# Regrouping the first expert layer of a Macaron block to 12, 28 and 24 tiles, and moving small steps between engines in its Mamba part

## The chip, the core and the metric

The kernel runs on one core of a Trainium2 chip. The metric is the device time of one execution in microseconds; times of whole kernels are medians over runs.

## The reference, cut to what matters

The input is 8 sequences of 1024 tokens with 128 channels, in fp32. Three parts follow one another, each behind a layer norm:

```python
x = x + 0.5 * ffn(layernorm(x))      # first expert layer
x = x + attn(layernorm(x))           # Mamba-2 block and gated MLP
x = x + 0.5 * ffn(layernorm(x))      # second expert layer, same weights

def ffn(x):                          # 8 experts, hidden 512, top 2
    scores = softmax(x @ Wg + bg)
    out_e = relu(x @ W1[e] + b1[e]) @ W2[e] + b2[e]
    top, idx = top_k(scores, 2)
    return sum(softmax(top) * out[idx])

def attn(x):
    h = mamba2(rmsnorm(x)) + x       # in-projection, convolution over 4 tokens, silu,
                                     # dt = softplus, A*dt, chunked scan, silu gate, out-projection
    hn = rmsnorm(h)
    return down(silu(gate(hn)) * up(hn)) + h
```

## The kernel before, in words

Tokens lie in 64 tiles of 128 rows, which stay on chip as X. Five engines work from queues of their own, written out by hand, and meet at semaphores: TensorE (matmuls and transposes), VectorE, ScalarE, GpSimd (also scatters and gathers through indirect DMAs) and SyncE (plain DMAs). Each engine works its instructions in the order in which they are written.

**An expert layer** goes through its tiles in three groups, `SIZES`, before (16, 28, 20) in the first layer and (24, 24, 16) in the second. The six groups are calls c = 0 to 5. Each call routes its tiles (norm, transposes at L998, logits, top 2, position of each token in the expert's list), GpSimd scatters the normed rows into a DRAM buffer `xs` (L450, two instructions a tile), and TensorE works through the list in "pairs" of 256 slots: a group of n tiles has n + 4 pairs. In a pair SyncE loads the slots (L398), TensorE transposes them (L1044), multiplies by W1 (L1060) and by W2 (L1085), and SyncE stores the rows to `ys` (L403). GpSimd gathers them back (L462), and VectorE adds them to X (L1634, L1639).

The first call of a layer routes alone, ahead of its pairs. The second does too in the first layer. The third call's transposes and logits are "riders": one rides along in each pair of the first call from pair 1 on (L1050, L1067), for two tiles each, so half the third group's size. Behind the last rider the rest of its routing runs on VectorE and ScalarE as a chain of stages, one a pair; the number of the stage is the number of the pair, counted on into the middle call, less half of the last group's size and less 1 (`since`). Stage 12 of the chain is reached at pair number 17 of that count (it writes the positions, L1557, and raises `placed`), and stage 13 raises `tiles_known`. GpSimd's order in a layer is: scatters of call 0, scatters of call 1, gathers of call 0, scatters of call 2, gathers of call 1, gathers of call 2 (in the first layer these last ones stand in the Mamba steps, four tiles a step, with their adds in VectorE's part of the step). TensorE transposes a pair's slots two pairs ahead of its down-projection, across the border of two calls too. SyncE waits for all scatters of the next call before it loads that call's first pair, ahead of the store of the fourth-last pair of this one:

```python
for u in range(TR):
    if c % GROUPS < GROUPS - 1:
        if u == 0:
            sp.wait_ge(scattered[c + 1], DMAS * 2 * SIZE[c + 1])
        slots_load(c + 1, u, u)
    slots_store(c, PAIRS[c] - TR + u, u)
```

**Mamba** is a pipeline over 16 chunks of four tiles with steps k = -1 to 17. Step k does the first half of chunk k + 1 (`ahead`: in-projection, convolution, softplus), the scan of chunk k (`now`), and the tail of chunks k - 1, k - 2 and k - 3 (`back1` to `back3`). The ramp is the first few steps, the drain the last ones, in which `ahead` and `now` are gone. GpSimd computes softplus (L509 to L526, whose last instruction writes DA) and then `decay` (L546): four heads' lower triangle times DA, one SLH buffer for each tile i of the chunk, two buffers in turn. TensorE multiplies each by a constant (L1197, the "triangle product"; the first one of a chunk stands behind products that need all four conv_silu outputs), and ScalarE takes the exponentials of the result (L795). Of the four blocks of the convolution VectorE does 0 to 2 and TensorE 3; ScalarE applies bias and silu to each (`conv_silu`, L848). In the tail VectorE makes the seed of two inverse square roots (L1845 to L1849, `seed`), GpSimd refines it in three Newton rounds (`newton`, L534 to L537) and scales the hidden rows with it (`norm_h`, L553), TensorE transposes these (`turn_h`, L1270) and multiplies by gate and up (L1281, L1285), VectorE multiplies the two (`gated`, L1866), TensorE projects down (L1291), VectorE adds into X (`finish`, L1871). GpSimd's `residual` (L559) adds X to the hidden rows.

Into the Mamba steps are woven the adds of the third group of the first layer (`add_last`, steps -1 to 3), the statistics and norms of the tiles for the second layer's calls (`norms`, `ln_root`), call 3's routing, and call 3's scatters (`SCATTERED_IN`: which tiles at which step, from step QUADS - 2 = 14 on). `norms(BEGIN[1], SIZE[1])` on VectorE stands at the end of step 0.

**The end.** Behind the last adds SyncE stores X in eight DMAs of eight tiles each.

Of the kernel before, what the change touches and what calls it, by code (L numbers as in the profile page):

```python
# [22 lines left out]
P = 128  # L23
# [5 lines left out]
SIZES = ((16, 28, 20), (24, 24, 16))  # L29
# [10 lines left out]
OUT = 8  # L40
# [81 lines left out]
def macaron(nc, x, cst, small, wmam, w1p, w2p, b2p, out):  # L122
    ctx = ExitStack()
    with ctx:
# [12 lines left out]
        xs, ys = ([of[i] for i in (0, 1, 2, 1, 3, 0)] for of in (xs_of, ys_of))  # L137
# [187 lines left out]
        SCATTERED_IN = {QUADS - 2: (0, 3), QUADS - 1: (3, 15), QUADS: (15, 19), QUADS + 1: (19, SIZE[3])}  # L325
# [42 lines left out]
        def _(sp):  # L368
# [57 lines left out]
            for t in range(0, TILES, OUT):  # L426
                sp.wait_ge(combined, TILES + t + OUT)
                sp.dma_start(out_v[:, t:t + OUT, :], X[:, t:t + OUT, :]).then_inc(s_out, DMAS)
            sp.wait_ge(s_out, DMAS * TILES // OUT)
# [3 lines left out]
        def _(pool):  # L433
# [108 lines left out]
            def decay(k, u, i):  # L542

                hold(m_da, k + 1)
                hold(m_r, QT * k + i - 1)
                pool.tensor_tensor(SLH[i % 2], rep(TRI, HEADS), bc(DA[u][:, 4 * i:4 * i + 4], P), ALU.mult  # L546
                                   ).then_inc(m_sl, 1)
# [31 lines left out]
            def step(k, u, ahead, now, roots, back2):  # L579
# [3 lines left out]
                if roots:  # L583
                    newton(k)
                if back2:
                    norm_h(k - 2, u)
# [6 lines left out]
                if k == QUADS - 2:  # L593
                    scatter(3, *SCATTERED_IN[k])
# [4 lines left out]
                if k == QUADS - 1:  # L599
                    ln_root(3, BEGIN[4], SIZE[4], 1)  # L600
                if k >= QUADS - 1:
                    scatter(3, *SCATTERED_IN[k])
                if ahead:
                    softplus_b(k + 1, v)
                    decay(k + 1, v, 0)
                    decay(k + 1, v, 1)
                    decay(k + 1, v, 2)
# [19 lines left out]
        def _(act):  # L627
# [162 lines left out]

            def exp_r(k, i):
                act.wait_ge(m_r, QT * k + i + 1)

                wait(act, m_mt, QT * (k - 1) + i + 1)
                act.activation(EX[i].rearrange("p h l -> p (h l)"), (psR, psX)[i % 2][:, :], ACT.Exp).then_inc(m_ex, 1)  # L795
# [54 lines left out]
            def step(k, u, ahead, now, back1, back2):  # L850
# [90 lines left out]
                if ahead:  # L941
                    conv_silu(n, v, 2)
# [489 lines left out]
        def _(dve):  # L1432
# [417 lines left out]

            def join(k, u):
# [35 lines left out]
            def step(k, u, ahead, now, back1, back2, back3):  # L1887
# [26 lines left out]
                if back1 or back2:  # L1914
                    seed(k)
                if back3:
# [78 lines left out]
                if second:  # L1995
                    chain(3, 11)
                if k - FIRST < SIZE[2] // GTILES:
                    add_last(2, k - FIRST)
                if k == 0:
                    norms(BEGIN[1], SIZE[1])  # L2000
                if ahead:
                    conv(n, v, 2)
# [97 lines left out]
```

## Time and profile before

| | |
|---|---|
| time, median of 3 runs | 1488.7 us (1487.14 to 1489.39) |
| the profiled execution's own time | 1486.78 us |
| its span, instructions | 1485.0 us, 32389 |
| TensorE matmul / weight load | 1277.5 us (86%) / 1078.7 us (73%) |
| VectorE | 982.1 us (66%) |
| ScalarE | 842.9 us (57%) |
| GpSimd | 780.1 us (53%) |
| TensorE's granted clock, mean | 0.956 |
| DMA | 105.77 MB, 71 GB/s |

Busy shares are means over stages. The first expert layer lasts until about 386 us, Mamba until about 1124, the second expert layer until the end. Times in the rows below are microseconds from the start of the span, which is 1.8 shorter than the time that the execution reports.

### The profile page before, as it was taken

What the parts mean: (1) busy time and instruction counts of PE and PEld (TensorE: products, weight loads), DVE (VectorE), ACT (ScalarE), POOL (GpSimd) and SP (SyncE); (2) the same over time, 40 slices, a digit from 0 to 9 for tenths busy, and PEclk for the clock granted to TensorE, in tenths of its full rate; (3) what the DMA queues carried; (4) which work ended last, traced back from release to release, by engine and by line L of the source; (5) the groups of instructions that cost most, each with busy time, mean ns of one, the idle gap of its engine ahead of it and who ended that gap; (6) DMA issues with size and microseconds to landing.
All of it is one profiled execution on the core that took longest, in us unless ns stands there. A gap on an engine that the chain in (4) does not pass through costs nothing. (4 is left out here: it accounts for less than half of the span.)

```text
span 1485.0 us, 32389 instructions
## 1 busy us (share of the span) xinstructions
PE 1277.5 (86%) x8731; PEld 1078.7 (73%) x8732; DVE 982.1 (66%) x3071; ACT 842.9 (57%) x2127; POOL 780.1 (53%) x1209
## 2 busy tenths in 40 slices
PE   4479999999776789999999999989868999998950
PEld 3469999999544566666667777657647999998950
DVE  6824564777557778888888778898516645555642
ACT  4336666666454556666667776556435666665620
POOL 0777277167354555445454333345661474774745
PEclk9999999999888899999999999999889999999985
DMA  9933344244100000000000000010001333442452
GB/s 349 354 97 113 86 124 122 81 111 122 42 15 15 10 6 15 1 1 1 1 1 1 1 1 1 2 59 10 36 27 60 92 117 101 121 123 84 120 156 69
DMA packets 120224, 105.77 MB, mean 71 GB/s; under 512 B 13584, under 2 KB 107792, under 8 KB 119568
## 3 DMA queue, kind: packets, MB, share of 16 engines
q1 hardware_dynamic: 103696, 70.49, 15.4%
q0 software_dynamic: 16384, 33.59, 7.7%
q8 instruction: 63, 1.03, 0.3%
q14 instruction: 81, 0.66, 0.2%
HBM read 49.50 MB, written 54.53 MB: 70 GB/s over the span
## 5 line engine op out<-in xcount | busy, mean ns | idle before, releaser
L462 POOL DMA_INDIRECT arena<-ys,pos x256 | 245.5, 959 | 201.5 <-DMA ys<-arena 125.4
L450 POOL DMA_INDIRECT xs<-arena,pos x256 | 247.6, 967 | 161.9 <-DVE pos L1557 84.9
L1060 PE MATMUL bank<-arena 128*128 128x128 f32 x2432 | 299.3, 277 | 2.1 <-ACT arena L678 2.1
L1085 PE MATMUL bank<-W,arena 128*128 x2432 | 298.5, 276 | 1.8 <-DVE arena L1606 1.8
L1060 PEld LDWEIGHTS bank<-arena 128*128 128x128 f32 x2432 | 286.2, 193 | 3.4 <-ACT arena L678 3.4
L1085 PEld LDWEIGHTS bank<-W,arena 128*128 128x128 f32 x2432 | 285.3, 193 | 2.3 <-issue 2.3
L1606 DVE TENSOR_SCALAR arena<-bank,arena 128x128 f32<-128x128 f32 x608 | 171.1, 344 | 155.8 <-PE bank L1060 109.4
L687 ACT ACTIVATE arena<-W 128x516 f32 x304 | 177.2, 641 | 62.7 <-ACT arena L693 37.2
L693 ACT ACTIVATE arena<-bank,arena 128x128 f32<-128x128 f32 x608 | 173.0, 375 | 2.5 <-PE bank L1060 2.5
L678 ACT ACTIVATE arena<-bank 128x256 f32<-128x256 f32 (+1 forms) x152 | 62.2, 409 | 177.1 <-PE bank L1044 146.3
L1626 DVE TENSOR_TENSOR arena<-bank,B 128x128 f32<-128x128 f32 x304 | 73.8, 284 | 68.4 <-PE bank L1085 62.6
L546 POOL TENSOR_TENSOR arena<-CST,arena 128x512 f32<-128x512 f32 x64 | 69.1, 1090 | 70.9 <-PE bank L1197 66.4
L1197 PE MATMUL bank<-arena,CST 128*128 128x512 f32 x128 | 73.1, 663 | 33.4 <-ACT arena L848 22.1
L1044 PE MATMUL bank<-CST,arena 128*128 128x128 f32 x304 | 59.8, 279 | 29.5 <-DMA arena<-xs 28.0
L1229 PEld LDWEIGHTS bank<-arena 128*128 128x128 f32 x512 | 66.7, 197 | 15.0 <-issue 9.3
L1760 DVE SCALAR_TENSOR_TENSOR arena<-arena,SMALL 128x512 f32<-128x512 f32 x96 | 75.6, 788 | 2.8 <-ACT arena L772 0.2
L1281 PE MATMUL bank<-arena,WMAM 128*128 128x512 f32 x128 | 70.1, 630 | 8.0 <-ACT arena L830 7.9
L1229 PE MATMUL bank<-arena 128*128 128x64 f32 x512 | 67.5, 277 | 10.9 <-DVE arena L1807 7.3
L830 ACT ACTIVATE arena<-bank 128x512 f32<-128x512 f32 x64 | 38.2, 596 | 67.7 <-PE bank L1281 66.6
L1866 DVE TENSOR_TENSOR arena<-bank,arena 128x512 f32<-128x512 f32 x64 | 44.1, 690 | 42.4 <-PE bank L1285 39.9
L789 ACT ACTIVATE arena<-bank 128x512 f32<-128x512 f32 x64 | 38.3, 599 | 57.6 <-PE bank L1209 57.4
L1285 PE MATMUL bank<-arena,WMAM 128*128 128x512 f32 x128 | 67.4, 609 | 2.9 <-DVE arena L1866 2.9
(265 smaller groups left out, 2385.0 us busy)
## 6 DMA issues: line engine op xcount, KB each, us to landing
arena<-xs SPq DMA_DIRECT2D x152, 128.0 KB
ys<-arena SPq DMA_DIRECT2D x152, 128.0 KB
W<-w2p SPq DMA_DIRECT2D x2, 2048.0 KB
xs<-arena SPq DMA_DIRECT2D x1, 4096.0 KB, 27.8
xs<-arena,pos POOLq DMA_INDIRECT x256, 2.4
arena<-ys,pos POOLq DMA_INDIRECT x256, 2.5
out<-X SPq DMA_DIRECT2D x8, 512.0 KB, 5.4
xs<-arena SPq DMA_DIRECT2D x1, 3584.0 KB, 35.7
```

What stands on the lines that cost most here:

```text
L450: pool.indirect_dma_start(out=xs[c], out_offset=bass.IndirectOffsetOnAxis(ap=pos[g][:, w, t:t + 1], axis=0), in_=xn_tile(c, t), in_offset= ...
L462: pool.indirect_dma_start(out=rows[:, w, :], out_offset=None, in_=ys[c], in_offset=bass.IndirectOffsetOnAxis(ap=pos[c % GROUPS][:, w, t:t ...
L687: act.activation(w1c[2 * r + a], W1[:, ds(e[a], 1), :], ACT.Copy).then_inc(w1_ready, 1)
L693: last = act.activation(Hh[par][:, h, 0:P], psHid[par][0][:, h * P:(h + 1) * P], ACT.Relu, bias=w1c[2 * r][:, HID + h:HID + h + 1])
L1060: last = pe.matmul(psHid[par][a][:, h * P:(h + 1) * P], w1c[2 * r + a][:, h * P:(h + 1) * P], xT[par][:, a * P:(a + 1) * P], start=True, s ...
L1085: last = pe.matmul(psOut[par][:, a * P:(a + 1) * P], Hh[par][:, h, a * P:(a + 1) * P], W2[:, ds(e[a], 1), h, :], start=(h == 0), stop=(h = ...
L1197: pe.matmul(R[:, :], LOW, SLH[i % 2].rearrange("p h l -> p (h l)"), start=True, stop=True).then_inc(m_r, 1)
L1229: last = pe.matmul(psY[:, h * HD:(h + 1) * HD], MT[i % 2][:, h, :], XD[i % 2][:, h * HD:(h + 1) * HD], start=False, stop=(h == HEADS - 1))
L1281: pe.matmul(psA[:, :], wm("gate")[:, b * P:(b + 1) * P], HT, start=True, stop=True).then_inc(m_ga, 1)
L1606: last = dve.tensor_scalar(Hh[par][:, h, P:2 * P], psHid[par][1][:, h * P:(h + 1) * P], w1c[2 * r + 1][:, HID + h:HID + h + 1], 0.0, ALU.a ...
L1626: last = dve.tensor_tensor(Yb[r][:, a:a + 1, :], psOut[r % 2][:, a * P:(a + 1) * P].unsqueeze(1), B2[:, ds(e[a], 1), :], ALU.add)
L1760: link(dve.scalar_tensor_tensor(CV[:, c, :], XR[u][:, b, t:t + 512], w[:, t:t + 1], CV[:, c, :], ALU.mult, ALU.add))
```

## The change

The first layer's groups become 12, 28 and 24 tiles, and the last group of the second layer uses the buffers of index 2, not 0, in DRAM. In each Mamba step the triangles 0 and 1 of the next chunk are made by ScalarE, as four copies with a scale each, ahead of its third and fourth conv_silu; GpSimd makes triangles 2 and 3. In steps 16 and 17 Newton (in nine instructions of VectorE in place of twelve of GpSimd) and `norm_h` stand on VectorE, behind the seed and ahead of `gated(k - 3, 3)`. Call 3's scatters are spread otherwise over GpSimd's queue of steps 14 to 17. VectorE's third convolution now stands ahead of `add_last`, and the norms of group 1's tiles stand in step -1 instead of step 0. The last group's tiles are stored in DMAs of four tiles, the others in DMAs of eight as before.

```diff
@@ -26,7 +26,7 @@
 NE, HID = 8, 512
 HB = HID // P
 GROUPS = 3
-SIZES = ((16, 28, 20), (24, 24, 16))
+SIZES = ((12, 28, 24), (24, 24, 16))
 FIRSTS = tuple(tuple(sum(s[:g]) for g in range(GROUPS)) for s in SIZES)
 GT = max(max(s) for s in SIZES)
 CALLS = 2 * GROUPS
@@ -134,7 +134,7 @@
 
         xs_of = [nc.dram_tensor(f"xs{i}", (PAIRS[c] * SLOTS, P), F32, kind="Internal").ap() for i, c in enumerate(STORE)]
         ys_of = [nc.dram_tensor(f"ys{i}", (PAIRS[c] * SLOTS, P), F32, kind="Internal").ap() for i, c in enumerate(STORE)]
-        xs, ys = ([of[i] for i in (0, 1, 2, 1, 3, 0)] for of in (xs_of, ys_of))
+        xs, ys = ([of[i] for i in (0, 1, 2, 1, 3, 2)] for of in (xs_of, ys_of))
         x_v = x.rearrange("b (t p) c -> p (b t) c", p=P)
         out_v = out.rearrange("b (t p) c -> p (b t) c", p=P)
 
@@ -322,7 +322,7 @@
         RIDE_AT = (1, 10)
         ROUTE_AT = 9
         CHAIN_AT = ROUTE_AT + SIZE[3] // (2 * GTILES)
-        SCATTERED_IN = {QUADS - 2: (0, 3), QUADS - 1: (3, 15), QUADS: (15, 19), QUADS + 1: (19, SIZE[3])}
+        SCATTERED_IN = {QUADS - 1: (6, 15), QUADS: (15, 20), QUADS + 1: (20, SIZE[3])}
 
         def xn_tile(c, t):
 
@@ -423,10 +423,10 @@
                                 sp.wait_ge(scattered[c + 1], DMAS * 2 * SIZE[c + 1])
                             slots_load(c + 1, u, u)
                         slots_store(c, PAIRS[c] - TR + u, u)
-            for t in range(0, TILES, OUT):
-                sp.wait_ge(combined, TILES + t + OUT)
-                sp.dma_start(out_v[:, t:t + OUT, :], X[:, t:t + OUT, :]).then_inc(s_out, DMAS)
-            sp.wait_ge(s_out, DMAS * TILES // OUT)
+            for t, n in [(t, OUT) for t in range(0, BEGIN[5], OUT)] + [(t, GTILES) for t in range(BEGIN[5], TILES, GTILES)]:
+                sp.wait_ge(combined, TILES + t + n)
+                sp.dma_start(out_v[:, t:t + n, :], X[:, t:t + n, :]).then_inc(s_out, DMAS)
+            sp.wait_ge(s_out, DMAS * (BEGIN[5] // OUT + SIZE[5] // GTILES))
 
 
         @block.gpsimd
@@ -543,6 +543,7 @@
 
                 hold(m_da, k + 1)
                 hold(m_r, QT * k + i - 1)
+                hold(m_sl, QT * k + i)
                 pool.tensor_tensor(SLH[i % 2], rep(TRI, HEADS), bc(DA[u][:, 4 * i:4 * i + 4], P), ALU.mult
                                    ).then_inc(m_sl, 1)
 
@@ -580,9 +581,11 @@
                 v = 1 - u
                 if now:
                     decay(k, u, 3)
-                if roots:
+                if k == QUADS - 2:
+                    scatter(3, 0, 1)
+                if roots and k < QUADS:
                     newton(k)
-                if back2:
+                if back2 and k < QUADS:
                     norm_h(k - 2, u)
                 if k - FIRST < SIZE[2] // GTILES:
                     gather_last(2, k - FIRST)
@@ -591,19 +594,18 @@
                 if k == ROUTE_AT - 1:
                     ln_root(2, BEGIN[3], SIZE[3], 1)
                 if k == QUADS - 2:
-                    scatter(3, *SCATTERED_IN[k])
+                    scatter(3, 1, 4)
                 if ahead:
                     softplus_a(k + 1, v)
                 if back2:
                     residual(k - 2, u)
                 if k == QUADS - 1:
+                    scatter(3, 4, 6)
                     ln_root(3, BEGIN[4], SIZE[4], 1)
                 if k >= QUADS - 1:
                     scatter(3, *SCATTERED_IN[k])
                 if ahead:
                     softplus_b(k + 1, v)
-                    decay(k + 1, v, 0)
-                    decay(k + 1, v, 1)
                     decay(k + 1, v, 2)
 
             for f in range(2):
@@ -788,6 +790,15 @@
                 wait(act, m_mt, I - 1)
                 act.activation(XT[i % 2], psX[:, :], ACT.Copy).then_inc(m_xt, 1)
 
+            def decay(k, u, i):
+
+                act.wait_ge(m_da, k + 1)
+                wait(act, m_r, QT * k + i - 1)
+                wait(act, m_sl, QT * k + i)
+                for h in range(HEADS):
+                    last = act.activation(SLH[i % 2][:, h, :], TRI, ACT.Copy, scale=DA[u][:, 4 * i + h:4 * i + h + 1])
+                last.then_inc(m_sl, 1)
+
             def exp_r(k, i):
                 act.wait_ge(m_r, QT * k + i + 1)
 
@@ -939,6 +950,8 @@
                 if now:
                     square(k, 2)
                 if ahead:
+                    decay(n, v, 0)
+                    decay(n, v, 1)
                     conv_silu(n, v, 2)
                     conv_silu(n, v, 3)
                 if back2:
@@ -1848,6 +1861,24 @@
                 link(dve.tensor_single_scalar(y, NV.bitcast(I32), 1, ALU.arith_shift_right))
                 dve.tensor_scalar(y, y, -1.0, MAGIC, ALU.mult, ALU.add).then_inc(m_seed, 1)
 
+            def newton(n):
+
+                dve.wait_ge(m_seed, n)
+                for it in range(3):
+                    link(dve.tensor_tensor(NW, NY, NY, ALU.mult))
+                    link(dve.scalar_tensor_tensor(NW, NW, -0.5, NV, ALU.mult, ALU.mult))
+                    last = dve.scalar_tensor_tensor(NY, NW, 1.5, NY, ALU.add, ALU.mult)
+                    if it < 2:
+                        link(last)
+                last.then_inc(m_nw, 1)
+
+            def norm_h(k, u):
+
+                dve.wait_ge(m_nw, k + 2)
+                dve.wait_ge(m_h, k + 1)
+                wait(dve, m_hT, k)
+                dve.tensor_tensor(HN, HH[u], bc(NY[:, QT:2 * QT], P), ALU.mult).then_inc(m_hn, 1)
+
             def join(k, u):
 
                 dve.wait_ge(m_nw, k + 1)
@@ -1913,6 +1944,9 @@
                     gated(k - 3, 2)
                 if back1 or back2:
                     seed(k)
+                if k in (QUADS, QUADS + 1):
+                    newton(k)
+                    norm_h(k - 2, u)
                 if back3:
                     gated(k - 3, 3)
                 if now:
@@ -1994,12 +2028,12 @@
                     weigh_w(k, u, 3)
                 if second:
                     chain(3, 11)
+                if ahead:
+                    conv(n, v, 2)
                 if k - FIRST < SIZE[2] // GTILES:
                     add_last(2, k - FIRST)
-                if k == 0:
+                if k == -1:
                     norms(BEGIN[1], SIZE[1])
-                if ahead:
-                    conv(n, v, 2)
                 if second:
                     chain(3, 12)
                 if back2:
```

## Rows read from the trace of the kernel before

**Rows 1.** Timeline of GpSimd's scatters (start us, us, engine, line, operation, idle before)

```profile
79.00 0.96 POOL L450 DMA_INDIRECT xs<-arena,pos  x1 [0.30 <-issue]
...
149.84 0.95 POOL L450 DMA_INDIRECT xs<-arena,pos  x1 [0.30 <-issue]
```

**Rows 2.** Timeline of TensorE, both expert layers

```profile
18.00 1.09 PE L998 MATMUL bank<-CST,arena 128*128 128x128 f32 x4
...
20.45 1.09 PE L998 MATMUL bank<-CST,arena 128*128 128x128 f32 x4
...
83.51 0.66 PE L1044 MATMUL bank<-CST,arena 128*128 128x128 f32 x2 [19.91 <-DMA arena<-xs]
...
92.69 1.95 PE L1085 MATMUL bank<-W,arena 128*128 x16
...
137.08 1.95 PE L1085 MATMUL bank<-W,arena 128*128 x16
...
175.72 1.95 PE L1085 MATMUL bank<-W,arena 128*128 x16
...
297.33 1.95 PE L1085 MATMUL bank<-W,arena 128*128 x16
...
1350.59 3.62 PE L1085 MATMUL bank<-W,arena 128*128 x16
```

**Rows 3.** Timeline of TensorE, first triangle product of steps -1, 0, 7

```profile
414.39 6.19 PE L1197 MATMUL bank<-arena,CST 128*128 128x512 f32 x7 [10.81 <-POOL arena L546]
...
457.04 2.04 PE L1197 MATMUL bank<-arena,CST 128*128 128x512 f32 x2 [10.52 <-ACT arena L848]
...
739.45 1.02 PE L1197 MATMUL bank<-arena,CST 128*128 128x512 f32 x2
```

**Rows 4.** What L1197 waited for, 380 to 700 us (us, times)

```profile
  ACT arena L848: 20.3, 4
```

**Rows 5.** Timeline of TensorE, Mamba's drain

```profile
1067.51 5.46 PE L1291 MATMUL bank<-WMAM,arena 128*128 128x128 f32 x32 [2.89 <-DVE arena L1866]
...
1086.52 1.12 PE L1270 MATMUL bank<-CST,arena 128*128 128x128 f32 x4 [10.71 <-POOL arena L553]
```

**Rows 6.** Timeline of GpSimd, Newton's first instruction of step 16

```profile
1080.60 0.21 POOL L534 TENSOR_TENSOR arena<-arena 128x8 f32<-128x8 f32 x1
```

**Rows 7.** Timeline of VectorE, step 16: seed ends, gated(13, 3)

```profile
1066.68 0.17 DVE L1849 TENSOR_SCALAR arena<-arena 128x8 int32<-128x8 int32 x1
1066.76 0.69 DVE L1866 TENSOR_TENSOR arena<-bank,arena 128x512 f32<-128x512 f32 x1
```

**Rows 8.** DMA issues of the page: output stores (KB, us to landing)

```profile
out<-X SPq DMA_DIRECT2D x8, 512.0 KB, 5.4
```

**Rows 9.** Timeline of VectorE: first logits taken, third group's positions placed

```profile
24.90 0.29 DVE L1570 TENSOR_TENSOR arena<-bank,SMALL 128x128 f32<-128x128 f32 x1 [2.85 <-PE bank L1014]
...
210.74 0.18 DVE L1557 CAST pos<-rb 128x40 int32<-128x40 f32 x1
```

**Rows 10.** ScalarE: a group of the page, then its timeline, step 7

```profile
L693 ACT ACTIVATE arena<-bank,arena 128x128 f32<-128x128 f32 x608 | 173.0, 375 | 2.5 <-PE bank L1060 2.5
...
727.10 0.71 ACT L772 ACTIVATE arena<-arena,SMALL 128x512 f32<-128x512 f32 x1
...
736.58 0.67 ACT L848 ACTIVATE arena<-bank,SMALL 128x512 f32<-128x512 f32 x1
...
738.99 0.60 ACT L830 ACTIVATE arena<-bank 128x512 f32<-128x512 f32 x1 [1.74 <-PE bank L1281]
```

**Rows 11.** Timeline of GpSimd, DA of steps 0 and 7

```profile
446.36 0.22 POOL L526 TENSOR_TENSOR arena<-arena,ANEG 128x16 f32<-128x16 f32 x1 [0.18 <-POOL arena L525]
...
736.58 0.22 POOL L526 TENSOR_TENSOR arena<-arena,ANEG 128x16 f32<-128x16 f32 x1 [0.18 <-POOL arena L525]
```

**Rows 12.** Timeline of VectorE, step 0: adds begin, norms begin

```profile
443.65 1.14 DVE L1634 SCALAR_TENSOR_TENSOR X<-arena,wtop,X 128x128 f32<-128x128 f32 x4
...
446.90 1.05 DVE L1455 TENSOR_TENSOR mean<-st 128x28 f32<-128x28 f32 x1
```

## The prediction

> **What bounds the kernel now.** I read the chain that ended last first, to see which engine sets the end in which stage, then each engine's order of work in the stretches that the change touches, and last the waits of TensorE. A "pair" is one trip of an expert loop (two tiles of slots), "D" the start of a pair's down-projection on TensorE, k a step of the Mamba loop.
>
> First layer: GpSimd issues indirect scatters one after another, 1.265 us apart (79.00 to 149.84 is 56 of them) [rows 1]. TensorE's first transpose comes at 83.51, 4.51 us after the last scatter of the first group is issued [rows 2], so the start hangs on GpSimd. From there TensorE runs pairs back to back: 4.44 us each where they carry riders (92.69 to 137.08 is ten), 3.86 for the ten after that, 3.80 in the second group (175.72 to 297.33 is 32) [rows 2]. Later scatters are hidden.
>
> Mamba: TensorE is nearly always busy, but in the ramp it waits. At k=-1 10.81 us for GpSimd's first triangle, and in the four steps after it 20.3 us in all for conv_silu on ScalarE, which waits for VectorE's third convolution [rows 3, 4]. In the steady steps it does not wait there. In the drain it waits 10.71 us at 1086.52 for norm_h, because Newton stood on GpSimd's queue behind 24 scatters and began only at 1080.60, though its seed was ready at 1066.85 [rows 5 to 7].
>
> Second layer: only the start of its first group is touched; the rest follows at fixed distances. The end: gathers, two adds, a 512 KB store that takes 5.4 us to land [rows 8].
>
> **The change, part by part.**
>
> *Groups of 12, 28, 24.* The pairs stay 76 (16+32+28 for 20+32+24). The first scatter is 8 instructions shorter: 8 x 1.265 = 10.1. Its route has one group of four tiles less, 2.45 us on TensorE (18.00 to 20.45), for which VectorE waits 2.85 [rows 2, 9]; statistics of four tiles fewer and lists a quarter narrower give about 1.8 more (0 to 2.5, my estimate). So TensorE starts 14.4 earlier (12.5 to 15), at 69.1, and D of the first pair is 92.69 - 14.4 = 78.3. The group now has 12 riders: 12 x 4.44 + 4 x 3.86 = 68.7, D of the second group 147.0. Its scatters: the first at about 66.6 (as soon as its positions are there), the last 55 x 1.265 later at 136.2, transposable 4.5 later at 140.7. TensorE wants them two pairs ahead of 147.0, at 139.3: 1.4 of stall. D = 148.4.
>
> The third group's positions are placed further on, as the list of stages now starts two pairs later against the riders and the first group is four pairs shorter: after pair 14 of the second group, not pair 8. Before, that was 210.74 - 175.72 = 35.0 after D [rows 2, 9]; now 35.0 + 6 x 3.8 = 57.8. The 24-tile gather ahead of it ends long before. Then 48 scatters: the last is issued 0.3 + 47 x 1.265 = 59.8 later, at D + 117.6, transposable at D + 122.1. TensorE wants it 30 pairs after D, less 0.3: D + 113.7. That is a stall of 8.4 us, and a slow restart as at 1350.59, where after a wait for a load a down-projection takes 3.62 against 1.95 [rows 2]: with the next products some 2.4 more. SyncE's stores of the last four pairs queue behind the same wait, but their buffers are not wanted before it ends. So D of the third group is 148.4 + 121.6 + 10.8 = 280.8, 16.5 ahead of 297.33. Its four extra pairs cost 15.2. The last adds of the middle group now end pairs before the group does, 0.9 saved. First layer: 16.5 - 15.2 + 0.9 = 2.2 gained. Bounds: 13 gained if the stall were absent, 4 lost if start and stall both come out at their bad ends. The other DRAM buffer for the last group costs nothing; it is long free.
>
> *Triangles 0 and 1 on ScalarE.* Each is four copies of 128 x 128 with a pointer scale. The nearest rows are 128 x 128 with a pointer bias, 0.375 long, partly overlapped by the next, and 512 wide with a pointer scale, 0.71 [rows 10]. I take 0.30 from start to start, 2.4 for the eight; bounds 2.0 and 3.0. The Trainium skill (ScalarE: Activation LUTs, What ACT_TABLE_LOAD costs) says 186 ns + 0.833 ns an element, 93 ns more for a pointer operand and 93 ns of overlap; by it an estimate of 0.29 each and 2.3 for eight, which would change the sum by less than a microsecond.
>
> They stand ahead of conv_silu 2 and 3 and wait for DA, and TensorE's triangle product 0 waits for both silus. Steady step: DA at 736.80; then 2.4 + 0.62 + 0.71 gives 740.55, where TensorE came at 739.45 without waiting [rows 3, 10, 11]. That is 1.1 late. The gate, the table load and the exponentials move with it, but TensorE has moved too. Six steps (k = 4 to 8 and 14) look like this, late by 0.7 to 1.1: 5.4 lost. In k = 9 to 11 TensorE arrives later, in 12 and 13 ScalarE waits for VectorE anyway: nothing. Bounds: 0 lost (2.0, and slack elsewhere) to 10 (3.0).
>
> *Ramp.* k=-1: triangle 0 used to be ready one GpSimd instruction after DA; now the silus stand behind both triangles: 2.4 + 1.3 in place of 1.1, 2.5 lost (414.39 to 416.9). VectorE's norms there fall into its wait for TensorE. k=0: the adds at 443.65 and the norms at 446.90 stood ahead of the third convolution [rows 12]; now it starts at 443.65 and ends about when DA is there, at 446.58 [rows 11]; + 2.4 + 1.35 gives 450.4 in place of 457.04, 6.6 gained. k = 1, 2, 3: of the other 9.8 us of waits [rows 4] the adds (3.2 us) go off the path, and DA + 3.8 is the new limit: by the same reckoning 1.7, 2.4 and 1.3, 5.4 together. k=4 has a gather of 8 (10 us of GpSimd ahead of a softplus that waits for ScalarE at the same time) and an add of 3.2 us behind the convolution: 0. Ramp: 9.5 gained (6 to 12).
>
> *Drain.* k=16: Newton is now nine VectorE instructions of about 0.21, norm_h one of 0.69 by the row of the same size, 2.6 together, ahead of gated(13, 3) and so of down: 1067.51 becomes 1070.1 [rows 5, 7]. All up to the output projection, after which TensorE fell idle at 1075.8 (1086.52 less 10.71), shifts to 1078.4, and turn_h follows at once instead of at 1086.52: 8.1 gained. What follows no longer comes after idleness, where four transposes took 1.12 at 1086.52 and the gates after them were slow too; 2.2 more (0 to 3). k=17: Newton and norm again ahead of gated and down, and norm_h had not been waited for: 2.6 lost. 7.7 gained (4 to 9). Scatters: 4 tiles at k=14 in GpSimd's waits, 2 at k=15 in another, the last eight instructions behind residual(15), ending near 1106, which is some 8 us ahead of need. Everything after shifts along, since scatters, gathers and pairs of the second layer keep their distances.
>
> *Last quads stored singly.* The final store is 256 KB: 5.4 us has a fixed part; 2.1 gained (0 to 2.7).
>
> Sum: 2.2 + 9.5 - 5.4 + 7.7 + 2.1 = 16.1. The profiled execution took 1486.8, 1.9 below the median of 1488.7: 1470.7 there, 1472.6 as a median.
>
> **Rivals.** (a) The steady delay does not appear: DA is waited for by less, or TensorE's small waits elsewhere shrink by as much. For it: TensorE has waits for VectorE of up to 1 us in several steps. Against: those are ended within the step, after the delay. 1467. (b) The first layer has no stall at the third group, if the chain of routing stages ended earlier: 1472.6 - 10.8 = 1462; against it stands the stage's fixed pair. (c) The drain and the start give less: down is slow after a wait lengthened by 2.6 (2.5 lost), the 2.2 behind turn_h are not there, and the start is 12.5 earlier, not 14.4. For it: down took 5.46 us after 2.89 of idleness [rows 5]. 16.1 - 6.6 = 9.5, so 1479. (d) Slower: ScalarE becomes the bound of the Mamba step. The exponentials, behind gate, copy and a table load, come too late for triangle products 2 and 3, and the first product of the next chunk waits too. The other terms gain 21.5, so over 15 steps this decides from 1.45 us a step; at 2.2 a step it is +12, 1500. Against: ScalarE idles 1.74 us right behind the silus, until 738.99 [rows 10].
>
> **How the numbers follow.** Forecast 0.52, (a) 0.13, (b) 0.08, (c) 0.19, (d) 0.05, none of these 0.03. Range 1463 to 1482; the likeliest case alone 1468 to 1477. A change under 0.2% (3 us) is about what a measurement of this kernel can't tell from none. Slower is (d); of (c) and of what is unnamed 0.05 may stay within 3 us; the rest is faster: 0.90, 0.05, 0.05.
>
> **What would show it.** TensorE's first L1044 at about 69; a stall of some 8 us two pairs ahead of the third group; the first product of a steady Mamba step waiting about 1 us for conv_silu, and at k=0 near 450 less the first layer's gain; no wait for norm_h in the drain, but a longer one ahead of down; the last store landing in some 3.5 us. Wrong if W1's weights hold the start, if a copy with a pointer scale costs over 0.4 us, or if the positions of the third group are placed at another pair.

## The result, and the profile after

The changed kernel takes 1483.6 us (median of 8 runs, 1480.89 to 1486.64) beside 1490.36 us for the kernel before (8 runs): ratio 0.9954, 95% interval 0.9937 to 0.997, so 6.8 us less, between 4.5 and 9.4. Forecast were 16.1 us less, 1472.6, with a range up to 1482: the direction was right, the size less than half, and the time lies above the range. The two profiled executions stand 3.5 us apart (span 1485.0 and 1481.5); where that comes from can be read to a tenth of a microsecond.

The first layer. Two rows of DMA traffic over the first 90 us, 40 slices of 2.25 us each (the busy share of the DMA engines in tenths, and the rate), of the kernel before:

```profile
DMA  0999999999999999999999999999998311114631
GB/s 15 305 328 299 290 309 422 421 378 312 361 435 442 411 437 415 379 422 419 413 419 417 415 411 395 382 373 366 379 368 302 118 40 47 62 58 127 197 113 58
```

and of the changed one:

```profile
DMA  0999999999999999999999999999999785311144
GB/s 15 316 288 307 293 366 421 335 331 299 405 452 433 417 415 391 370 428 406 410 417 399 397 393 382 371 373 373 370 368 371 285 244 160 117 47 40 58 124 117
```

Weights and zero fills keep the DMA engines full until 70 us in both; in the changed kernel, with the scatters among them, traffic trails off until 76. Before, the last scatter of the first group (79.00) [rows 1] came after all that. SyncE's slot loads (start, us), before:

```profile
81.25 3.51 SPq L398 DMA_DIRECT2D arena<-xs  x5
```

and in the changed kernel, with GpSimd's last scatter of the first group and its first of the second:

```profile
70.64 5.48 SPq L398 DMA_DIRECT2D arena<-xs  x5
...
63.76 0.95 POOL L450 DMA_INDIRECT xs<-arena,pos  x1 [0.30 <-issue]
65.31 1.15 POOL L450 DMA_INDIRECT xs<-arena,pos  x1 [0.59 <-DVE pos L1570]
```

The scatter issued at 63.76 lets SyncE go only at 70.64, 6.9 us later (2.25 before), and the load takes 4.2 until TensorE starts at 74.86 (2.3 before, 81.25 to 83.51). TensorE of the changed kernel (line numbers are each kernel's own; 1057, 1098, 1210, 1283, 1304 here are 1044, 1085, 1197, 1270, 1291 before):

```profile
74.86 0.66 PE L1057 MATMUL bank<-CST,arena 128*128 128x128 f32 x2 [15.98 <-DMA arena<-xs]
...
83.26 1.95 PE L1098 MATMUL bank<-W,arena 128*128 x16
...
152.01 1.95 PE L1098 MATMUL bank<-W,arena 128*128 x16
...
275.48 0.69 PE L1057 MATMUL bank<-CST,arena 128*128 128x128 f32 x2 [8.72 <-DMA arena<-xs]
...
285.60 1.95 PE L1098 MATMUL bank<-W,arena 128*128 x16
...
418.13 2.90 PE L1210 MATMUL bank<-arena,CST 128*128 128x512 f32 x3 [13.54 <-ACT arena L859]
...
455.63 2.04 PE L1210 MATMUL bank<-arena,CST 128*128 128x512 f32 x2 [5.50 <-ACT arena L859]
...
740.90 1.10 PE L1210 MATMUL bank<-arena,CST 128*128 128x512 f32 x2 [1.21 <-ACT arena L859]
...
1074.37 5.80 PE L1304 MATMUL bank<-WMAM,arena 128*128 128x128 f32 x30 [5.42 <-DVE arena L1897]
...
1083.07 0.60 PE L1283 MATMUL bank<-CST,arena 128*128 128x128 f32 x4
```

The first down-projection comes 9.4 earlier than before (83.26 for 92.69), that of the third group 11.7 earlier (285.60 for 297.33) [rows 2], and four more pairs cost 15.2.

ScalarE and GpSimd in step 7, the counterpart of [rows 10, 11]:

```profile
736.89 2.67 ACT L799 ACTIVATE arena<-CST,arena 128x128 f32<-128x128 f32 x8 [0.76 <-POOL arena L526]
...
740.08 0.67 ACT L859 ACTIVATE arena<-bank,SMALL 128x512 f32<-128x512 f32 x1
...
736.64 0.22 POOL L526 TENSOR_TENSOR arena<-arena,ANEG 128x16 f32<-128x16 f32 x1 [0.18 <-POOL arena L525]
```

Stage by stage, from the starts of TensorE's steps in both traces (plus is gained):

| stretch | forecast | measured |
|---|---|---|
| first layer | +2.2 | -2.3 |
| step -1 | -2.5 | -1.2 |
| step 0 | +6.6 | +4.5 |
| steps 1 to 3 | +5.4 | +3.2 |
| step 4 | -0.9 | -2.0 |
| steps 5 to 8 | -3.6 | -5.4 |
| steps 9 to 13 | 0 | +0.3 |
| step 14 and drain | +6.8 | +7.3 |
| second layer | 0 | -0.9 |
| stores | +2.1 | 0 |
| sum | 16.1 | 3.5 |

(The forecast gave 5.4 for steps 4 to 8 and 14 together; 0.9 is a sixth of it.)

### The profile page after: what moved, and what is told of

Same layout as the page of the kernel before. It is cut to its first block and busy times, and to the rows that moved or that the text cites. A ratio compares the mean times of both kernels' runs of the same rounds, so it can differ in the third digit from the quotient of the medians.

```text
span 1481.5 us, 32445 instructions
## 1 busy us (share of the span) xinstructions
PE 1277.6 (86%) x8731; PEld 1078.4 (73%) x8732; DVE 966.4 (65%) x3097; ACT 878.4 (59%) x2250; POOL 742.9 (50%) x1151
## 5 line engine op out<-in xcount | busy, mean ns | idle before, releaser
L547 POOL TENSOR_TENSOR arena<-CST,arena 128x512 f32<-128x512 f32 x32 | 33.6, 1049 | 106.9 <-PE bank L1210 103.7
L1773 DVE SCALAR_TENSOR_TENSOR arena<-arena,SMALL 128x512 f32<-128x512 f32 x96 | 72.0, 750 | 2.6 <-ACT arena L774 0.2
L791 ACT ACTIVATE arena<-bank 128x512 f32<-128x512 f32 x64 | 38.3, 599 | 58.0 <-PE bank L1222 57.9
L1304 PE MATMUL bank<-WMAM,arena 128*128 128x128 f32 x512 | 62.3, 282 | 9.1 <-DVE arena L1897 9.1
```

Source lines behind the costliest of these rows:

```text
L1304: last = pe.matmul(psB[:, i * P:(i + 1) * P], AT[:, b, i * P:(i + 1) * P], wm("down")[:, b * P:(b + 1) * P], start=(b == 0), stop=(b == 3))
```

## The experiments

Each was timed beside the kernel before; none leaves work out. "Ratio" is to the kernel before, with its 95% interval.

| run | edits in it | median us | ratio |
|---|---|---|---|
| changed kernel | all | 1483.6 | 0.9954 (0.9937 to 0.997) |
| e1 | all, triangles on GpSimd | 1472.5 | 0.9882 (0.9863 to 0.9902) |
| e2 | all, last zero fill at the second call | 1481.97 | 0.9956 (0.994 to 0.9972) |
| e3 | groups | 1494.63 | 1.0037 (1.0025 to 1.005) |
| e4 | drain | 1482.29 | 0.9946 (0.9928 to 0.9965) |
| e5 | ramp order | 1478.35 | 0.9917 (0.99 to 0.9935) |
| e6 | triangles | 1489.85 | 1.0007 (0.9991 to 1.0023) |
| e7 | all, triangles behind silu | 1469.9 | 0.9857 (0.9835 to 0.9878) |
| e8 | ramp order, drain, stores | 1469.15 | 0.9857 (0.9839 to 0.9876) |
| e9 | e7 with the old groups | 1467.0 | 0.9846 (0.9827 to 0.9866) |
| e10 | e7 with groups 12, 32, 20 | 1475.85 | 0.9904 (0.9885 to 0.9922) |
| e11 | e7, last fill behind the first loads | 1465.15 | 0.9835 (0.9812 to 0.9857) |
| e12 | e9 with stores of eight | 1467.05 | 0.9846 (0.9826 to 0.9866) |
| e13 | ramp order, triangles | 1486.13 | 0.9983 (0.9968 to 0.9997) |
| e14 | triangles, behind silu | 1493.7 | 1.0026 (1.0013 to 1.004) |

**e1: triangles back on GpSimd.**

```diff
@@ ScalarE @@
-                    decay(n, v, 0)
-                    decay(n, v, 1)
                     conv_silu(n, v, 2)
                     conv_silu(n, v, 3)
@@ GpSimd @@
+                    decay(k + 1, v, 0)
+                    decay(k + 1, v, 1)
                     decay(k + 1, v, 2)
```

> The changed kernel with triangles 0 and 1 made by GpSimd again, everything else as changed. Theory A (the triangles on ScalarE are what ate the gain): in the changed kernel the first triangle product of every step from -1 to 1 starts 4.2 to 4.4 us behind DA, since ScalarE copies eight times (2.6 us) and then does two conv_silu (1.3 us); with GpSimd it can start 1.5 us behind DA. That gives back 2.7 + 2.9 + 2.7 us in steps -1 to 1, 1 to 2 us in steps 2 and 3, and the 8.2 us that TensorE lost between steps 4 and 14: 18 us in all, 1465 us (1462 to 1469) against 1483.6 for the changed kernel. Theory B (GpSimd's own chain to DA is what is late, whoever makes the triangles): the steps from 4 on stay as late as now and only step -1 gains, 1480 to 1483 us.

Measured: 0.0072 of 1489, 10.7 us less than the changed kernel, where 18 were expected. Theory A holds in kind. In step 0 of this run DA, its triangle and TensorE:

```profile
449.99 0.33 POOL L526 TENSOR_TENSOR arena<-arena,ANEG 128x16 f32<-128x16 f32 x1 [0.18 <-POOL arena L525]
450.60 2.10 POOL L546 TENSOR_TENSOR arena<-CST,arena 128x512 f32<-128x512 f32 x2 [0.27 <-POOL arena L526]
...
451.69 2.07 PE L1200 MATMUL bank<-arena,CST 128*128 128x512 f32 x2 [2.84 <-POOL arena L546]
```

1.7 us from DA to the product, 4.4 in the changed kernel (DA at 451.27, product at 455.63). The expectation was too high by what step 2 gives back: it takes 47.6 us for 42.3, with 2.3 us more of waits for VectorE and for the silu, and a granted clock of 0.89 for 0.92; of the 5.3 us, 2.1 are TensorE's longer busy time at that clock, and what decides the clock is not resolved.

**e2: the last zero fill later.**

```diff
@@ SyncE @@
             fill(2)
-            fill(3)
...
+                    if c == 1:
+                        fill(3)
                     with sp.Fori(0, PAIRS[c] // TR - 1) as jj:
```

> The changed kernel with one edit: the last of SyncE's four zero fills (3.58 MB, for call 4's buffer) is issued at the head of the second call's loads instead of ahead of the first ones. Theory A (the start is now bound by DMA traffic of weights and zero fills, behind which the last scatters and the first slots land): 3.58 MB at the 370 to 420 GB/s of that stretch are 9 us of traffic less; TensorE's first transposes come at 68 to 69 instead of 74.9, the second group then stalls some 2 us for its 56 scatters, and 4 to 5 us remain: 1479 us (1477 to 1481). Theory B (something else holds the start, the routing or GpSimd's queue): first transposes stay at 74.9 and the time at 1483.6, within 1.5.

The time did not move; the start did:

```profile
68.28 0.66 PE L1058 MATMUL bank<-CST,arena 128*128 128x128 f32 x2 [9.18 <-DMA arena<-xs]
...
159.30 0.68 PE L1058 MATMUL bank<-CST,arena 128*128 128x128 f32 x2 [4.58 <-DMA arena<-xs]
...
146.44 0.56 SPq L377 DMA_DIRECT2D xs<-arena  x1
147.35 0.39 SPq L397 DMA_DIRECT2D arena<-xs  x1
```

So the start was held by DMA traffic, 6.6 us of it, as theory A says. Much of the gain went into a new wait: the slots of the second group's fifth pair, issued at 147.35 behind the fill of 146.44, are there only at 159.30. The Trainium skill (DMA: Bandwidth & Descriptors, Queues, rings and completion order) says that SyncE's DMAs use one ring on each of the DMA engines and that descriptors are consumed there in ring order; this trace agrees, with 12 us for a load of 128 KB behind a fill of 3584 KB.

**e3, e4, e5, e6: each edit alone,** as in the diff of the change: e3 `SIZES` and the buffer index, e4 `newton`, `norm_h` and the scatters, e5 the order of `conv`, `add_last` and `norms`, e6 `decay` on ScalarE.

> The kernel before with only the groups of the first layer at 12, 28, 24 (and the last call's DRAM buffer as in the change). Theory A (start held by DMAs at about 75, stall of 11 us at the third group as in the changed kernel's trace): the first layer ends 2.3 us later than before and nothing after it reacts, 2 us slower than before (0.5 to 4 slower). Theory B (the prediction's sum, with a start at 69): 2.2 us faster than before.

e3: 5.5 us slower, more than either theory gave. The first layer ends 2.0 later, as A says. Most of the rest is step 4: with 24 tiles the last group has a sixth quad (four tiles that are gathered and added in one Mamba step), whose gathers and adds stand in that step. TensorE's step 4 before, then in e3 (columns as printed, with the granted clock third from the end):

```profile
590.82:629.03 38.21, 36.93 (x198) 26.28 (x198) 31.19 (x74) 25.11 (x59) 17.16 (x41) 1.00 0.01 2
```

```profile
593.52:634.37 40.85, 37.16 (x198) 26.32 (x198) 34.51 (x86) 24.80 (x59) 24.65 (x49) 1.00 0.06 14
```

40.85 for 38.21 at the same clock: 2.6 us. Another 1.7 us of this trace is step 9, at a granted clock of 0.96 for 1.00.

> The kernel before with only the drain's edits: Newton and the row norm on VectorE in steps 16 and 17, and call 3's scatters spread anew. Theory A (the drain's gain stands by itself): the wait of 10.7 us for norm_h goes, down comes 2.6 later in each step, 7.5 to 8.5 us faster than before, as between the two traces. Theory B (part of it came only because TensorE was already late in the changed kernel's drain, so that its waits overlapped): 4 to 6 us faster.

e4: 8.0 us faster, theory A. Here and below microseconds are the ratio's difference times 1489. The wait ahead of down is 5.4 us, the wait for norm_h is gone.

> The kernel before with only VectorE's ramp reordered: the third convolution ahead of the adds of the first layer's last group, and the norms of group 1 in step -1. Theory A (step by step, the changed kernel without ScalarE's triangles stands 8.3 us better than the kernel with only the new groups by the start of step 5): 7 to 10 us faster than before, all of it in steps 0 to 2. Theory B (medians must add up: groups +5.5, drain -8, both and this and the stores -17.5): 13 to 15 us faster.

e5: 12.4 us faster (interval 9.7 to 14.9), between the theories; in its trace 9.1 by the start of step 1, 11.3 by step 5 and 11.8 by step 14. TensorE's product of step 0 stands at 448.34, which was 457.04 [rows 3].

> The kernel before with only triangles 0 and 1 moved to ScalarE. Theory A (the copies cost 2.6 us a step, which TensorE feels wherever DA is what it waits for): 1.5 us lost in step -1, nothing in steps 0 to 3 where the late third convolution hides the copies, 1 to 1.5 in each of six steady steps: 8 us slower than before (6 to 10). Theory B (the prediction's steady loss, with the ramp hiding all): 5 slower or less. Had the edit any gain of its own, from GpSimd being freed, it would show here as less than 3 slower.

e6: no measurable difference, and neither theory: the steady loss is there (6.4 us over steps 4 to 8 in its trace), but steps -1 to 3 come out 4.2 better than before and steps 12 and 13 2.4 better. In steps 0 and 12 TensorE follows VectorE's third convolution, and VectorE is less busy. That does not carry the whole ramp: of the 4.7 us gained in steps 1 to 3, 3.2 are less busy time of TensorE, at a granted clock of 0.96 and 0.92 in steps 1 and 2 for 0.92 and 0.89 before. In e4, whose ramp is that of the kernel before, steps 0 to 3 came out 3.8 worse than before, at 0.81 and 0.88 in steps 0 and 1 for 0.88 and 0.92. So 4 us in the ramp of one trace can be the clock. Step 7, before:

```profile
707.26:745.86 38.60, 37.37 (x200) 26.67 (x200) 32.47 (x77) 24.76 (x57) 17.47 (x41) 1.00 0.01 1
```

and in e6:

```profile
707.03:747.11 40.08, 37.59 (x200) 26.69 (x200) 30.88 (x77) 27.28 (x65) 15.00 (x39) 1.00 0.01 1
```

VectorE's 77 instructions take 32.47 us beside GpSimd's four triangles and 30.88 beside two. One group holds nearly all of it: the eight norms, before and in the changed kernel.

```profile
736.61 3.60 DVE L1735 TENSOR_SCALAR arena<-X,mean,rs 128x128 f32<-128x128 f32 x8
```

```profile
736.67 2.13 DVE L1748 TENSOR_SCALAR arena<-X,mean,rs 128x128 f32<-128x128 f32 x8
```

The Trainium skill (SBUF — State Buffer, SBUF: two separate sides) says that VectorE and GpSimd share a pair of ports, which a GpSimd instruction, or a VectorE instruction in a two-port mode or with two inputs in SBUF, holds as a lock to its end while the other engine waits. These rows fit that, 1.5 us a step; no run shows the lock itself.

**e7 and e8: the order on ScalarE, and the old groups.**

```diff
@@ e7, ScalarE, against the change @@
-                    decay(n, v, 0)
-                    decay(n, v, 1)
                     conv_silu(n, v, 2)
                     conv_silu(n, v, 3)
+                    decay(n, v, 0)
+                    decay(n, v, 1)
@@ e8, against e1 @@
-SIZES = ((12, 28, 24), (24, 24, 16))
+SIZES = ((16, 28, 20), (24, 24, 16))
```

> The changed kernel with ScalarE's triangles behind conv_silu 2 and 3 instead of ahead of them. Theory A (what TensorE waits for is triangle 0 and both silus in one queue, 8 copies and 2 silus): the silus go into ScalarE's wait for DA, triangle 0 is there 1.4 us behind DA as on GpSimd, and most of the 11 us between the changed kernel and the one with GpSimd's triangles comes back: 1473 us (1471 to 1477). Theory B (ScalarE's total of work is what counts: gate, table load and exponentials come 2.6 us later all the same and triangle products 2 and 3 wait for GpSimd's and ScalarE's later buffers): 1480 us or more.

e7: 14.4 us less than the changed kernel (0.9857 for 0.9954), more than theory A had. In its step 7 on ScalarE, GpSimd and TensorE:

```profile
724.24 0.71 ACT L859 ACTIVATE arena<-arena,SMALL 128x512 f32<-128x512 f32 x1
724.86 0.67 ACT L859 ACTIVATE arena<-bank,SMALL 128x512 f32<-128x512 f32 x1
725.43 2.66 ACT L799 ACTIVATE arena<-CST,arena 128x128 f32<-128x128 f32 x8
...
724.86 0.21 POOL L526 TENSOR_TENSOR arena<-arena,ANEG 128x16 f32<-128x16 f32 x1 [0.18 <-POOL arena L525]
...
727.73 1.02 PE L1210 MATMUL bank<-arena,CST 128*128 128x512 f32 x2
```

The silus go while DA is being made, four copies are done by 726.8, and TensorE comes at 727.73 without waiting. ScalarE's amount of work is the same as in the changed kernel, so theory B falls. By the traces, steps -1 to 3 give 11.4 us and steps 4 to 8 give 4.4; of the first, 2.6 are TensorE's shorter busy time in step 1, at a clock of 0.95 for 0.87.

> The changed kernel with the groups back at 16, 28, 20 and all triangles on GpSimd: drain, ramp order and stores alone. Theory A (the new groups cost 5.5 us by themselves, 2 in the first layer and 2.6 to 3 in step 4, where a sixth quad's gathers and adds now stand): 5 us faster than with GpSimd's triangles and the new groups, 1467 us (1464 to 1470), 0.984 of before. Theory B (with the ramp reordered the sixth quad costs nothing, so that the groups cost only 2): 1470 to 1472.

e8: theory A's direction with 3.7 us (0.0025) in place of 5 against e1; the intervals overlap. Against the kernel before it is 21.3 us, and e4 and e5 alone give 8.0 and 12.4: ramp order and drain add up.

**e9 to e12: looking for a faster version.** e9 is e7 with `SIZES` 16, 28, 20; e10 with 12, 32, 20 (one small weight buffer laid into free room for it); e12 is e9 with the stores of before.

```diff
@@ e11, SyncE, against e7 @@
             fill(2)
-            fill(3)
...
                             slots_load(c, u, u)
+                        if c == 0:
+                            fill(3)
```

> The changed kernel with the groups back at 16, 28, 20 and ScalarE's triangles behind conv_silu 2 and 3. Theory A (the two gains are independent: 3.7 us between old and new groups, 3.7 between triangles behind the silus and triangles on GpSimd): 0.983 of before, 1465 us (1462 to 1468). Theory B (with the old groups GpSimd has no sixth quad to gather, so it is not short of time and ScalarE's triangles bring nothing over GpSimd's): the same as with the old groups and GpSimd's triangles, 1469 us.

e9: 0.9846 against 0.9857 of e7 and of e8, 1.6 us each, inside the intervals: which theory holds is not settled.

> The changed kernel with the triangles behind conv_silu and groups of 12, 32, 20. Theory A (the third group's stall comes from the late stage 12 of a chain behind 12 riders, and the 2.4 us of step 4 from the sixth quad; with 20 tiles in the third group both go, and the price is the second group's 64 scatters, whose last is issued at 145 and which TensorE wants at 146 less their landing: a stall of 4 us and 2 of slow restart): 5 us less in the first layer and 2.4 in step 4 than with 12, 28, 24, 1462 us (1460 to 1466). Theory B (the stall in the second group grows to what the third's was, since loads and stores queue behind it too): 1468 to 1471.

e10: 7.0 us slower than e7, where theory A had it faster and theory B about equal, so both estimates fall. GpSimd's first and last scatter of the second group, and TensorE:

```profile
69.83 1.22 POOL L451 DMA_INDIRECT xs<-arena,pos  x1 [4.10 <-DVE pos L1571]
...
149.74 0.96 POOL L451 DMA_INDIRECT xs<-arena,pos  x1 [0.30 <-issue]
...
154.14 0.69 PE L1058 MATMUL bank<-CST,arena 128*128 128x128 f32 x2 [12.70 <-DMA arena<-xs]
```

The positions of 32 tiles came 4.1 us too late for GpSimd, which I had left out, and TensorE wanted the slots at 141.4, not 146: 12.7 us of stall in place of 4.

> The changed kernel with the triangles behind conv_silu, and SyncE's last zero fill issued right behind the first four loads of the first call, not ahead of them. In the earlier run with this fill at the head of the second call TensorE's first transposes came at 68.3 as theory A said, but slots of the second call then landed 4.6 us late behind the fill. Theory A (only that collision ate the gain, and four pairs of 4.4 us cover a fill of 9 us): start at 68 to 69, 1 to 2 us of stall ahead of the second group, 5 us less than with the fill ahead: 1465 us (1463 to 1468). Theory B (the second and third group wait for GpSimd's scatters at a time that does not move with the start, so an earlier start is given back there): 1469 to 1471.

e11: 3.3 us less than e7 by the ratios (intervals overlap; the expectation was 5), the lowest median of all. Its trace is clearer: first transposes at 68.05, 0.26 us of stall ahead of the second group, Mamba's first step at 385.60 for 392.93 in e7.

> The kernel with groups 16, 28, 20 and the triangles behind conv_silu, with all output stores of eight tiles again. Theory A (what follows the last add takes 5.5 us in the profile of every kernel run so far, with a last store of 512 or of 256 KB): the time of the same kernel with single stores, within its noise of 2 us, and 5.4 to 5.6 us from the last add to the end of the span. Theory B (the prediction's 2.1 us): 2 us slower, 7.5 us from the last add to the end.

e12: equal to e9. From the end of VectorE's last add to the end of the span it is 5.5 us before, 5.4 in the changed kernel, 5.5 in e9 and 5.6 in e12, although the quickest store lands after 2.3 us in the changed kernel and 3.2 before. The last adds, before and changed:

```profile
1478.36 1.14 DVE L1639 SCALAR_TENSOR_TENSOR X<-arena,wtop,X 128x128 f32<-128x128 f32 x4
```

```profile
1474.94 1.14 DVE L1652 SCALAR_TENSOR_TENSOR X<-arena,wtop,X 128x128 f32<-128x128 f32 x4
```

**e13 and e14: what makes the triangles cost.** Alone the edits give +5.5 (groups), -12.4 (order), +1.0 (triangles), -8.0 (drain) and 0 (stores, from e12), -13.9 in sum, and together -6.8.

> The kernel before with two edits: VectorE's ramp reordered, and triangles 0 and 1 on ScalarE ahead of conv_silu 2 and 3. Theory A (the reordered ramp makes DA what TensorE waits for in steps -1 to 3, and the copies then stand on that path): the order's 12.4 us less 9 to 10, 3 us faster than before (1 to 5), 1486 us. Theory B (the new groups or the drain are what makes the triangles costly): 11 us faster than before, 1478 us.

e13: 2.5 us faster, where the ramp's order alone gives 12.4. Theory A holds: the triangles cost 9.8 us on top of the reordered ramp.

> The kernel before with triangles 0 and 1 on ScalarE, behind conv_silu 2 and 3. Theory A (moving them off GpSimd relieves VectorE by 1.5 us a step, which pays where VectorE is late: steps 0 to 3, 12 and 13; behind the silus they cost nothing in the steady steps): 6 us faster than before (4 to 8), 1483 us. Theory B (the gain of the ramp in the run with the triangles alone was chance, a better clock in those steps): within 2 us of before.

e14: 3.9 us slower, against both theories, in the same edit that saved 14 us in e7. Against e6 it is 2.8 us slower, with overlapping intervals. Its step 0 on ScalarE and TensorE:

```profile
456.97 0.72 ACT L856 ACTIVATE arena<-arena,SMALL 128x512 f32<-128x512 f32 x1 [10.69 <-DVE arena L1772]
457.60 0.67 ACT L856 ACTIVATE arena<-bank,SMALL 128x512 f32<-128x512 f32 x1
458.17 2.07 ACT L796 ACTIVATE arena<-CST,arena 128x128 f32<-128x128 f32 x6
...
459.49 2.08 PE L1207 MATMUL bank<-arena,CST 128*128 128x512 f32 x2 [9.98 <-ACT arena L796]
```

and of e6, the copies ahead:

```profile
449.57 2.67 ACT L796 ACTIVATE arena<-CST,arena 128x128 f32<-128x128 f32 x8 [3.30 <-POOL arena L526]
456.98 0.72 ACT L856 ACTIVATE arena<-arena,SMALL 128x512 f32<-128x512 f32 x1 [4.74 <-DVE arena L1772]
...
458.42 2.05 PE L1207 MATMUL bank<-arena,CST 128*128 128x512 f32 x2 [8.93 <-ACT arena L856]
```

With the old order of the ramp the third convolution comes last (VectorE, about 456.9), DA long before it (449.3). Copies ahead of the silus then fill ScalarE's wait; behind them they follow the late silu, and TensorE's product comes 1.1 us later for a silu at the same time. With the new order DA comes last, and it is the other way round. One queue, two inputs: what waits for the later input has to stand last.

Step 12 shows the same at a full clock on both sides. There too the third convolution comes last. The whole step, then ScalarE, in e6 (copies ahead):

```profile
908.56:949.02 40.46, 38.23 (x203) 27.11 (x202) 35.94 (x90) 27.95 (x69) 14.38 (x40) 1.00 0.01 1
...
937.90 2.66 ACT L796 ACTIVATE arena<-CST,arena 128x128 f32<-128x128 f32 x8
940.47 0.70 ACT L856 ACTIVATE arena<-arena,SMALL 128x512 f32<-128x512 f32 x1
```

and in e14 (copies behind):

```profile
912.42:955.10 42.68, 38.60 (x203) 27.10 (x202) 35.91 (x90) 27.88 (x69) 14.20 (x40) 1.00 0.00 1
...
944.31 0.72 ACT L856 ACTIVATE arena<-arena,SMALL 128x512 f32<-128x512 f32 x1 [2.44 <-DVE arena L1772]
...
945.51 2.67 ACT L796 ACTIVATE arena<-CST,arena 128x128 f32<-128x128 f32 x8
```

The silu comes 31.9 us into the step in both, and the step is 2.2 longer with the copies behind. In steps 4 to 8, where DA is the later input, the copies behind are 0.8 to 1.6 us a step better (e14 beside e6), 5.3 in all. So the queue rule is shown in both directions. It does not explain e14's whole loss: its steps 0 to 3 are 10.8 us longer than e6's, and 8.0 of that is TensorE's busy time at granted clocks of 0.81, 0.88, 0.92 and 0.96 for 0.88, 0.96, 0.92 and 1.00. Whether the order of the copies brings that clock, or the trace caught it by chance, stays open.

## Why the prediction was wrong, step by step

**The start.** The failing step is the start itself, TensorE 14.4 earlier at 69.1, which took the landing from the row before (4.51 us behind the last scatter) to a time at which the DMA engines are still full. It was 74.86, and 11.1 us behind the last scatter. GpSimd's side was right: its first scatter came at 34.42 for 39.28, 4.9 earlier, where 4.3 was reckoned. e2 and e11 show that it is the fills: 3584 KB out of the way bring 68.3 and 68.0. "W1's weights hold the start" was named among what would make the prediction wrong; it was DMA traffic in general, and it was given no price. The first layer became 2.3 slower instead of 2.2 faster.

**The third group's stall** was right in place and size: 8.72 us of wait for the 8.4 forecast, 12.0 with the slow restart (285.60 less 152.01 and 32 pairs of 3.8) for 10.8. The 1.4 us of stall ahead of the second group did not come, since the later start left its scatters time. Rival (b) falls.

**The sixth quad.** "k=4: 0" saw the gathers and adds and let them lie beside other work. Alone they cost 2.6 us (e3), 1 on top of the triangles (step 4 is 40.24 in the changed kernel, 39.27 in e6, which has five quads).

**The ramp.** The mechanism was right, DA plus copies plus silus as the new limit, but 7.7 us was gained there in place of 12 (steps 0 to 3). The copies are 2.67, not 2.4 nor the 2.3 of the prediction's other estimate, and DA came later than reckoned: its own chain (from L518 to the start of L526) took 10.1 us in step 0 instead of 8.8, now beside the third convolution on VectorE. I counted DA as a fixed time; it moves with what runs beside it, though no run isolates what lengthened it. Step 1 lost 0.5 us where 1.7 were to be gained; 1.8 of that is TensorE's busy time at a granted clock of 0.87 for 0.92.

**The steady steps** were right in mechanism and too small: 1.1 to 1.8 us in each of steps 4 to 8, 6.4 us with the old groups (e6), where 0.9 a step, 4.5 for these five, was forecast. Rival (a) falls. Rival (d), ScalarE as the bound, falls by e7: the same work in another order costs at most 0.25 us in each of steps 5 to 8. What was not seen is that the loss is a matter of order, and that GpSimd's triangles slow VectorE. The 1.9 us that the changed kernel loses in step 10 is the clock: granted were 0.96 in that step for 1.00 (TensorE at 2.4 GHz with a short stretch at 1.2).

```profile
828.39:870.28 41.89, 41.24 (x223) 29.96 (x222) 30.09 (x75) 31.72 (x78) 14.84 (x39) 0.96 0.01 1
```

**The drain** was right: 7.3 in the trace for step 14 and the drain (6.8 forecast), 8.0 alone (7.7). VectorE's nine Newton instructions stand 0.20 us apart, as reckoned with 0.21. Of rival (c) the late start held, and went further than it had (8.7 us earlier, not 12.5); the slow down-projection showed 0.3 us (5.80 for 5.46) of its 2.5.

**The stores** were to give 2.1; they give nothing (e12). The fixed part of what follows the last add was larger than a rate from bytes allowed.

So the sum failed in five terms, start, ramp, sixth quad, steady steps and stores, all in one direction, the start the most. Rival (c) at 1479 was the nearest in time, but for only one of its reasons; the ramp, the sixth quad and the stores stand in no rival.

## What to carry to other kernels

When an instruction moves into another engine's queue, ask which of the inputs that meet there comes last in each stage; the one that waits for the last input belongs behind the others, and an edit that changes which is last (here the ramp's order) turns a free move into one of 10 us. A distance read from the trace, as from a scatter to its landing, belongs to the traffic around it: before it is carried to an earlier time, read the DMA row of that time. Edits that are each measured alone don't add up when one decides what another lies beside.

## What the runs showed that I had not expected

- GpSimd's triangles cost VectorE 1.5 us a step (3.60 for 2.13 us for the same eight instructions).
- A load of 128 KB issued 0.9 us behind a fill of 3584 KB on the same queue landed after 12 us (e2); with four pairs of slots loaded ahead of the fill instead, it delayed nobody (e11).
- A steady step of Mamba at a granted clock of 0.96 takes 1.7 to 2.1 us more than at 1.00. Which steps these are changes from kernel to kernel, and in the ramp the same code showed 0.81 in one trace (e4) and 0.88 in another (before), so single steps of two traces are compared only with their clocks.
- The time from the last add to the end of the span was 5.4 to 5.6 us in every profile, for last stores of 512 and of 256 KB.
